# Key-value stage three tiles deep, node-table steps moved, key row and gate exponential reordered

**Profiler page.** The page is one execution under the profiler, slowest core; times in us unless marked ns, Lnnn a source line. Parts: engine busy times, 40 slices in busy tenths (PEclk is TensorE's granted clock), DMA queues, the critical chain, the costliest instruction groups (busy, mean ns, idle before and its releaser), DMA issues.

```text
span 1706.4 us, 36082 instructions
## 1 busy us (share of the span) xinstructions
PE 1446.1 (85%) x11853; PEld 1169.2 (69%) x11853; DVE 1216.5 (71%) x3717; ACT 804.4 (47%) x1817; POOL 672.4 (39%) x817
## 2 busy tenths in 40 slices
PE   4876678999888899998979999897999888479995
PEld 3654458877766677876657887665888777457764
DVE  7456768888576788875768887577777758737774
ACT  6555534444453555443534444453444421146772
POOL 2000055445500345443004555500555523528896
PEclk9859979999999899999979999998999997579998
DMA  5000242112211111122102222300224332464541
GB/s 135 1 25 25 86 143 64 57 55 59 64 41 51 38 57 56 53 61 75 51 7 58 63 59 61 93 10 1 63 63 109 90 47 68 109 197 109 143 110 28
DMA packets 70810, 114.57 MB, mean 67 GB/s; under 512 B 20290, under 2 KB 50822, under 8 KB 70648
## 3 DMA queue, kind: packets, MB, share of 16 engines
q0 software_dynamic: 33936, 68.55, 14.6%
q1 hardware_dynamic: 36712, 43.97, 8.9%
HBM read 97.25 MB, written 17.78 MB: 67 GB/s over the span
## 4 chain that ended last, share of the span: by engine, by line
PE 55%; DVE 21%; ACT 11%; issue 9%; DVEq 1%; POOL 1%; DMA 0%; ACTq 0%; POOLq 0%; SPq 0%
PE PA L1643 24%; PE PH L1643 15%; PE PC L1935 3%; ACT HFB L781 2%; PE PH L1950 1%; ACT HHB L778 1%; DVE ZN L994 1%; DVE HLB L1180 1%; DVE HLB L1596 1%; PE PT L1812 1%; PE PC L1755 1%; PE PT L1713 1%; DVE VL L1100 1%; ACT HFB L746 1%; PE PT L1791 1%
## 5 line engine op out<-in xcount | busy, mean ns | idle before, releaser
L640 POOL DMA_INDIRECT GB<-node_table,IB x400 | 394.6, 987 | 90.1 <-issue 70.5
L1643 PE MATMUL PH<-Z2B,W1H 128*128 128x250 f16 (+2 forms) x1536 | 350.2, 316 | 27.0 <-DVE Z2B L1171 16.7
L638 POOL TENSOR_TENSOR PPAD<-PPAD 128x1 f32<-128x1 f32 x200 | 47.8, 239 | 615.1 <-PE PC L1935 605.9
L1643 PE MATMUL PA<-W2H,HHB 128*125 128x256 f16 (+1 forms) x928 | 254.3, 274 | 1.1 <-ACT ZN L938 0.5
L1643 PE MATMUL PA<-W2H,HLB 128*125 128x256 f16 (+1 forms) x928 | 253.7, 273 | 0.0
L1643 PE MATMUL PA<-W2L,HHB 128*125 128x256 f16 (+1 forms) x928 | 253.7, 273 | 0.0
L1643 PE MATMUL PH<-Z2B,W1L 128*128 128x375 f16 (+2 forms) x768 | 242.2, 315 | 0.0
L1643 PEld LDWEIGHTS PH<-Z2B,W1H 128*128 128x128 f16 x1536 | 142.0, 99 | 116.7 <-issue 29.9
L767 ACT ACTIVATE Z2B<-PT 128x250 f16<-128x250 f32 x100 | 34.4, 379 | 365.5 <-PE PT L1812 365.3
L778 ACT ACTIVATE HHB<-PH,B1C 128x375 f16<-128x375 f32 (+1 forms) x320 | 168.0, 525 | 73.4 <-PE PH L1643 72.3
L1180 DVE TENSOR_TENSOR HLB<-HFB,HHB 128x375 f16<-128x375 f32 (+1 forms) x320 | 150.9, 482 | 27.6 <-ACT HFB L781 27.5
(11 more groups left out here) (311 smaller groups left out, 3486.7 us busy)
## 6 DMA issues: line engine op xcount, KB each, us to landing
AB<-in_L_ffn_w SPq DMA_DIRECT2D x8, 1024.0 KB, 9.1
ZB<-in_L_ffn_w SPq DMA_DIRECT2D x8, 1024.0 KB, 8.6
GB<-node_table,IB POOLq DMA_INDIRECT x400, 2.8
SW<-in_L_mix_W SPq DMA_DIRECT2D x4, 1024.0 KB, 8.4
HHB<-in_L_mix_W SPq DMA_DIRECT2D x4, 1024.0 KB, 5.5
dispatched<-OH POOLq DMA_DIRECT2D x16, 249.9 KB, 6.0
QTB<-dispatched SPq DMA_DIRECT2D x8, 451.5 KB
X<-in_x SPq DMA_DIRECT2D x5, 560.0 KB
```

The lines of the kernel that those rows point to most:

```text
L638: pool.tensor_tensor(PPAD[:, 2 + q:3 + q], PPAD[:, 0:1], PPAD[:, 1:2], ALU.add)
L640: pool.indirect_dma_start(out=GB[:, s, i, :], out_offset=None, in_=TAB, in_offset=bass.IndirectOffsetOnAxis(ap=IB[:, 2 * q + i:2 * q + i + ...
L1643: ins = pe.matmul(o, st(a, c), mv(b, c), start=(start and n == 0), stop=(stop and n == 3 * k - 1), **kw)
```

**Starting point.**

- time, median of 3 runs: 1709.53 us (1707.42 to 1710.19)
- the profiled execution: 1708.43 us, its span 1706.4 us
- PE busy: 1446.1 us (85%)
- DVE busy: 1216.5 us (71%)
- ACT busy: 804.4 us (47%)
- POOL busy: 672.4 us (39%)
- the chain that ended last: PE 55%, DVE 21%, ACT 11%, issue 9%
- key matmuls of the first and last tile (L1746): 124.4 and 1164.3 us

**Task.**

```python
xn = _layernorm(x)                                   # (3125, 256)
x = x + gnn(xn, edges, W, b) + mix(xn[None])[0]      # side by side
x = x + ffn(_layernorm(x))                           # top-1 of 8 experts, capacity

# gnn
out = segment_sum(dinv[src] * dinv[dst] * (xn @ W)[src], dst) + b ; leaky_relu(out, 0.2)

# mix, each of 4 layers
h = layernorm(x, g1, b1)
q = softmax(split(h @ Wq) * scale, axis=-1)          # over the 32 channels of a head
k = softmax(split(h @ Wk) * scale, axis=-2)          # over all 3125 nodes
v = split(h @ Wv)
context = einsum('bhnd,bhne->bhde', k, v)
x = x + einsum('bhnd,bhde->bhne', q, context) @ Wo + bo
h = layernorm(x, g2, b2)
x = x + gelu(h @ W1 + bb1) @ W2 + bb2
```

**Change tried.** Keys and values go in turn into three banks, PA0, PA1 and PH0. EH, EL, VH and VL have three buffers each; the float32 exponential EF keeps two. The context of a tile is taken two tiles behind. The queries of group 0 all go through PH1. The table's steps move: `normal` from two tiles behind to none, ScalarE's `table` to one behind, `table_low` to two, `own` to three on TensorE and four on ScalarE; the degrees are computed at tile 0, and TensorE's third tile waits for them, as they lie in PH0. In later layers the last group's normalisation, transposes and maxima move 3 to 4 tiles later. TensorE makes the next layer's first key row behind the first tile of the last second product (`y`) and not ahead of it. In the gate, ScalarE takes the exponential of group g-1 ahead of the copies of group g. Routing buffers become views of KVH and KVL.

```diff
-    TAB_AT = 2
+    TAB_AT = 0
-    ZS2_AT = range(1, 1 + TG)
-    ZT2_AT = range(3, 3 + TG)
-    ZL2_AT = range(4, 4 + TG)
-    KM2_AT = range(9, 9 + 2 * KD)
+    ZS2_AT = range(5, 5 + TG)
+    ZT2_AT = range(6, 6 + TG)
+    ZL2_AT = range(7, 7 + TG)
+    KM2_AT = range(12, 12 + 2 * KD)
...
+        PKV = (PA[0], PA[1], PH[0])
...
 # ScalarE
-                act.activation(EF[:, b, :], PA[b][0:P, 0:D], ACT.Exp, scale=SCALE / WS).then_inc(exp_done, 1)
-                act.wait_ge(ctx_mm, n + 1)
+                act.activation(EF[:, b, :], PKV[t % 3][0:P, 0:D], ACT.Exp, scale=SCALE / WS).then_inc(exp_done, 1)
+                act.wait_ge(ctx_mm, n)
...
-                table(t - TAB_AT)
-                own(t - TAB_AT - 3)
+                table(t - TAB_AT - 1)
+                own(t - TAB_AT - 4)
...
             for g in range(G):
+                if g >= 1:
+                    gate_exp(g - 1)
                 if g >= 2:
                     act.wait_ge(lg_mm, g - 1)
                 for j in range(TG):
...
-                if g >= 1:
-                    gate_exp(g - 1)
...
 # VectorE
+                dve.sem_inc(deg_mm, 1)
...
-                if t == NT1:
+                if t == NT1 + 1:
                     first_part(0)
-                if t == TAB_AT - 1:
+                if t == 0:
                     degrees()
                 normal(t - TAB_AT)
-                table_low(t - TAB_AT - 1)
+                table_low(t - TAB_AT - 2)
...
 # TensorE, kv
-                pe.wait_ge(vl_done, n + 1)
-                three(PA[b][0:P, 0:2 * D], lambda a, k: Z1[a][:, k, ds(t * P, P)],
+                pe.wait_ge(vl_done, n)
+                three(PKV[t % 3][0:P, 0:2 * D], lambda a, k: Z1[a][:, k, ds(t * P, P)],
...
 # TensorE, body
                 if last:
-                    if not final:
-                        head(l + 1, 0)
                     pe.wait_ge(x2_done, it * TG + 1)
...
                     y(it, j)
+                    if j == 0 and last and not final:
+                        head(l + 1, 0)
...
 # TensorE, keys
+                    if first and t == 2:
+                        pe.wait_ge(deg_mm, 2)
                     kv(l, t, t % 2)
-                    if t in (1, NT1 + 1):
+                    if t in (2, NT1 + 2):
                         open_part(l, int(t > NT1))
-                    if t >= 1:
-                        context(l, t - 1, (t - 1) % 2)
-                    if t == NT1:
+                    if t >= 2:
+                        context(l, t - 2)
+                    if t == NT1 + 1:
                         close_part()
...
-                        q(0, l * G, KQ_AT.index(t))
+                        q(0, l * G, KQ_AT.index(t), (PH[1], PH[1]))
...
+                context(l, T - 2)
+                context(l, T - 1)
                 if first:
                     for t in range(T - TAB_AT - 3, T):
                         own(t)
...
-                context(l, T - 1, (T - 1) % 2)
```

More of the change, by code:

```diff
@@ L181, in build @@
         KR = [sb(f"KR{n}", [128, D], f16) for n in range(2)]
-        VH = sb("VH", [P, 2, KD, 130], f16)
-        VL = sb("VL", [P, 2, KD, 130], f16)
+        VH = sb("VH", [P, 3, KD, 130], f16)
+        VL = sb("VL", [P, 3, KD, 130], f16)
         RS = sb("RS", [128, KD], f32)
@@ L203, in build @@
         EF = HFB[0:P, 0:2 * D].rearrange("p (b d) -> p b d", b=2)
-        EH, EL = [HFB[0:P, (2 + n) * D:(3 + n) * D].bitcast(f16).rearrange("p (b d) -> p b d", b=2) for n in range(2)]
+        EH, EL = [HFB[0:P, 2 * D + n * 3 * D // 2:2 * D + (n + 1) * 3 * D // 2].bitcast(f16).rearrange("p (b d) -> p b d", b=3) for n in range(2)]
         HE = HFB[:, 0:3 * CP].rearrange("p (b n) -> p b n", b=3)
@@ L224, in build @@
         IOC = sb("IOC", [P, EX], f32)
-        IOE = sb("IOE", [P, EX], f32)
         TRI = sb("TRI", [P, P], f16)
@@ L238, in build @@
         OE = OH[0:P, :, :].rearrange("p i n -> p (i n)")[:, 0:T * EX].rearrange("p (t e) -> p t e", e=EX)
-        R1 = sb("R1", [P, 6, T], f32)
-        SIX = sb("SIX", [P, T], i32)
-        PW = sb("PW", [CT_, EX * NCT], f32)
+        tail_f, tail_i = [b[:, :, :, :].rearrange("p k a d -> p (k a d)").bitcast(dt) for b, dt in ((KVH, f32), (KVL, i32))]
+        R1 = tail_f[0:P, 0:6 * T].rearrange("p (n t) -> p n t", n=6)
+        PW = tail_f[0:CT_, 6 * T:6 * T + EX * NCT]
+        SIX = tail_i[0:P, 0:T]
+        TIX = tail_i[0:CT_, T:T + EX * NCT]
         MW = sb("MW", [128, 1], f32)
@@ L245, in build @@
         FLI = sb("FLI", [128, 1], i32)
-        TIX = sb("TIX", [CT_, EX * NCT], i32)
         ST = sb("ST", [P, TG, 6], f32)
@@ L594, in _ @@
             step(pool.iota(IOC[:, :], [[-1, EX]], base=EX, channel_multiplier=0, allow_small_or_imprecise_dtypes=True))
-            step(pool.iota(IOE[:, :], [[CP, EX]], base=0, channel_multiplier=0, allow_small_or_imprecise_dtypes=True))
             step(pool.memset(ON1[:, :], 1.0))
@@ L742, in kv @@
                 act.wait_ge(el_done, n + 1)
-                act.activation(EF[:, b, :], PA[b][0:P, 0:D], ACT.Exp, scale=SCALE / WS).then_inc(exp_done, 1)
-                act.wait_ge(ctx_mm, n + 1)
+                act.activation(EF[:, b, :], PKV[t % 3][0:P, 0:D], ACT.Exp, scale=SCALE / WS).then_inc(exp_done, 1)
+                act.wait_ge(ctx_mm, n)
                 act.wait_ge(exp_done, n + 1)
-                act.activation(EH[:, b, :], EF[:, b, :], ACT.Copy, scale=ES).then_inc(ehk_done, 1)
-                act.activation(VH[:, b, :, 0:128], halves(PA[b][0:P, D:2 * D]), ACT.Copy, scale=1.0 / WS).then_inc(vh_done, 1)
+                act.activation(EH[:, t % 3, :], EF[:, b, :], ACT.Copy, scale=ES).then_inc(ehk_done, 1)
+                act.activation(VH[:, t % 3, :, 0:128], halves(PKV[t % 3][0:P, D:2 * D]), ACT.Copy, scale=1.0 / WS).then_inc(vh_done, 1)
             def mid(l):
@@ L841, in _ @@
                     split(0, t)
-                table(t - TAB_AT)
-                own(t - TAB_AT - 3)
+                table(t - TAB_AT - 1)
+                own(t - TAB_AT - 4)
                 if t == KX_AT:
                     q_exp(0)
-            for t in range(T - TAB_AT, T):
+            for t in range(T - TAB_AT - 1, T):
                 table(t)
-            for t in range(T - TAB_AT - 3, T):
+            for t in range(T - TAB_AT - 4, T):
                 own(t)
@@ L1095, in kv @@
                 dve.wait_ge(exp_done, n + 1)
-                dve.wait_ge(ctx_mm, n + 1)
+                dve.wait_ge(ctx_mm, n)
                 dve.wait_ge(ehk_done, n + 1)
-                dve.scalar_tensor_tensor(EL[:, b, :], EF[:, b, :], ES, EH[:, b, :], ALU.mult, ALU.subtract).then_inc(el_done, 1)
+                dve.scalar_tensor_tensor(EL[:, t % 3, :], EF[:, b, :], ES, EH[:, t % 3, :], ALU.mult, ALU.subtract).then_inc(el_done, 1)
                 dve.wait_ge(vh_done, n + 1)
-                dve.scalar_tensor_tensor(VL[:, b, :, 0:128], halves(PA[b][0:P, D:2 * D]), 1.0 / WS, VH[:, b, :, 0:128],
+                dve.scalar_tensor_tensor(VL[:, t % 3, :, 0:128], halves(PKV[t % 3][0:P, D:2 * D]), 1.0 / WS, VH[:, t % 3, :, 0:128],
                                          ALU.mult, ALU.subtract).then_inc(vl_done, 1)
@@ L1123, in mid, with q_max @@
                 q_max(l * G + 1, 2)
-            def q_max(it, j):
+            def q_max(it, j, banks=PH):
                 n = it * TG + j
                 dve.wait_ge(q_mm, n + 1)
-                pq = PH[j % 2][0:P, 0:D].rearrange("p (h c) -> p h c", h=HEADS)
+                pq = banks[j % 2][0:P, 0:D].rearrange("p (h c) -> p h c", h=HEADS)
                 dve.tensor_reduce(QM[:, j, :], pq, AX.X, ALU.max).then_inc(d_q, 1)
@@ L1404, in _ @@
                 if t in KQ_AT:
-                    q_max(0, KQ_AT.index(t))
+                    q_max(0, KQ_AT.index(t), (PH[1], PH[1]))
                 if t in KN_AT:
                     q_norm(0, KN_AT.index(t))
-                if t == NT1:
+                if t == NT1 + 1:
                     first_part(0)
-                if t == TAB_AT - 1:
+                if t == 0:
                     degrees()
                 normal(t - TAB_AT)
-                table_low(t - TAB_AT - 1)
+                table_low(t - TAB_AT - 2)
                 if PEEL <= t < PEEL + 7:
@@ L1417, in _ @@
                 normal(t)
-            for t in range(T - TAB_AT - 1, T):
+            for t in range(T - TAB_AT - 2, T):
                 table_low(t)
@@ L1444, in keys @@
                     if t in KQ_AT:
-                        q_max(l * G, KQ_AT.index(t))
+                        q_max(l * G, KQ_AT.index(t), (PH[1], PH[1]))
                     if t in KN_AT:
@@ L1745, in kv, with context @@
                 pe.wait_ge(kr_done, l * 3 + part + 1)
-                pe.matmul(PA[b][0:P, 0:D], ONE[:, 0, 0:P], KR[part][:, :], start=False, stop=True,
+                pe.matmul(PKV[t % 3][0:P, 0:D], ONE[:, 0, 0:P], KR[part][:, :], start=False, stop=True,
                           skip_group_check=True).then_inc(kv_mm, 1)
```

(12 more changed lines are left out.)

**Predicted.** It took DVE's 63.0 us, PE close behind, as the first stage's floor and PE as the later stages' bound; 17 - 1 + 8 + 5 = 29 us, lowered to 26 us, gave 1683.5 us, between 1671 and 1698 us in 8 of 10 cases.

**After the run.** Run time went down by 2.5%.

| | before | after |
|---|---|---|
| median of 3 runs | 1709.53 us | 1666.28 us (1664.67 to 1667.15) |
| ratio, 95% interval | | 0.9748 (0.9726 to 0.9770) |
| profiled execution, its span | 1708.43, 1706.4 us | 1666.28, 1664.3 us |

The account below looks back on a forecast made before the run.

Parts of the forecast that it names:

- the sum (26 us): Whole kernel: gains of 17 - 1 + 8 + 5 = 29 us, forecast as 26 us because they partly overlap with waits elsewhere.
- a discount that did not come: Whole kernel: gains partly overlap with waits that appear elsewhere, so 29 us was lowered to 26 us.
- The first stage, forecast at 17 us: First key-value stage: the earlier normal step and third bank let PE and ACT run further ahead, gaining 17 us.
- 1 us for the degrees: First key-value stage: the wait for the degrees before the third tile costs about 1 us.
- TensorE's 28.2 us of waits: First key-value stage: PE's waits of 25.3 and 2.9 us, of which 60%, 17 us, was forecast to go.
- the three later stages, forecast at 8 us: Later key-value stages: already PE's; a third bank fills part of the starting gap, later last-group work unloads first tiles; 8 us.
- the 20.8 us that TensorE's matmuls waited at the context: Three later key-value stages: their share of the 46.1 us that PE waits at the context.
- The fear that VectorE's work would crowd in tiles 7 to 11: Every key-value stage: crowded DVE work helps stop PE; part of the slower case, about 1725 us; slower by over 0.2%: 0.03.
- The key row: Next layer's key row behind the first second product: hides up to 7.3 us of PE's key-maximum waits; 5 us taken.
- The gate's gain, priced at nothing: Gate: the changed order of the exponential and copies was forecast to gain nothing.
- The forecast's slower way: Key-value stages: single-bank queries and crowded DVE work stop PE, 4 us more each, about 1725 us; slower by over 0.2%: 0.03.

**Why the prediction was right or wrong.**

**The main cause of the 43 us was named beforehand, and the time was still outside the range.** The forecast was 1683.5 us, between 1671 and 1698; measured were 1666.28 us. The direction was right, the sum (26 us) was short by 17 us. Of these, 7.0 us lie in the three later key-value stages, 3.8 us in the stretches that hold the key row, 2.9 us in the first stage with its end, and 3 us in a discount that did not come.

**Main cause: the order of the node table's steps in the first key-value stage.** In each tile ScalarE's table step waited for VectorE's normal step at the end of VectorE's work on the same tile, and VectorE's next tile waited for ScalarE: 38.5 us of waits on ScalarE and 30.7 us on VectorE, no engine full. With the table's order alone changed, two banks kept, the kernel took 1691.22 us against 1710.22 us, 19.0 us faster; ScalarE's wait fell to 2.9 us and the first stage from tile 0 to 24 from 84.9 to 71.2 us. With only this order put back, the changed kernel lost 23 us of its 43 (ratio 0.9884 instead of 0.9748). So this order is worth 19 to 23 us, about half of the gain; the third bank, the later places of the last group and the key row make most of the rest.

**The first stage, forecast at 17 us less 1 us for the degrees, was right in mechanism and nearly in size.** It gave 13.3 us between tile 0 and tile 24 and 5.6 us behind it, 18.9 us. The size is in part luck. TensorE's 28.2 us of waits, of which I took 60%, went almost wholly, and new ones came, 11.7 us for the table's low part and 2.8 us, not 1 us, for the degrees. The forecast also credited the third bank, and there it was wrong: with three banks alone the stage became 7.5 us longer (92.5 us), and with the new order of the steps stage and end took 81.5 us with two banks and 80.3 to 82.0 us with three, no clear difference.

**The step that failed most: the three later stages, forecast at 8 us, gave 15.0 us.** I took 8 of the 20.8 us that TensorE's matmuls waited at the context, holding that the stages were TensorE's already, busy 52.6 of 56.5 us in the second one. That window was cut too short: it began 4.3 us behind the stage's first key row and left out nearly all of the stage's longest stop, of 2.65 us. The whole stage took 60.1 us with TensorE busy 53.7 us. Nor do the waits of the matmuls hold the whole of the stops. Counted from the start of one matmul to the start of the next, the stops at the context took 7.4 us of the second stage, where the matmuls' waits say 5.4 us and the weight loads' 9.0 us; in the changed kernel 1.4 us are left, about 1.5 us of other stops came instead, and the stage is 4.5 us shorter. At 486.7 us of the span before, the context's matmul started 0.40 us late and its row shows 0.23 us of this, as the row of the matmul ahead lasts 0.16 us beyond the 0.11 us after which the next one can start. The Trainium skill, Perfetto Trace Analysis, section "Summary: the profiler window per engine type", says that a TensorE row ends at an estimated end. The trace agrees so far as the row of a 256-column matmul lasts 0.27 us where such matmuls start 0.11 us apart.

The parts also overlap little. With three banks alone the three stages took 56.8 us each instead of 60.1, 61.7 and 60.1 us, 11.5 us less in all; in the changed kernel with two banks they took 58.3 us each, 7.0 us less; both together gave 15.0 us. The later places of the last group gave 1.2 us in each stage when the third bank was there. The fear that VectorE's work would crowd in tiles 7 to 11 did not come true in size: the one stop of this kind, for the normalised tile, is 1.7 us. In the third stage 1.6 us are clock: it ran at 0.97 before and at 1.00 after.

**The key row, made behind the first tile of the last second product, was forecast at 5 us and lies in stretches that gave 8.8 us.** The stop that it hides was 1.94 us in each of three layers, 5.8 us. What was left out is the clock behind a stop. In the first layer before, the first tile of the second product behind this stop took 4.8 us at a granted clock of 0.64; the same piece took 3.1 us at 1.00 in the two other layers. That is 1.7 us. In the first layer the first 3.5 us behind the context's transpose also ran at 0.81 before and at 1.00 after, by my estimate from these two numbers 0.7 us. Together these are 8.2 of the 8.8 us. With key row and gate put back, the three stretches grew by 6.5 us, and again one of the three pieces took 4.8 us.

**The clock as a whole was missing from the sum.** Besides the pieces just named, the end of the first stage ran at 0.61 and now runs at 1.00. The Trainium skill, TensorE: Matmul & The Clock Gate, section "What's actually happening", says that the clock is set by how busy the array has been recently. The traces agree in part: the half clock came behind the stop of 1.94 us in one layer, and not behind the same stop in the two others.

**The discount was wrong.** From the sum of 29 us I took 3 us for gains that overlap with waits elsewhere. Nothing was taken back in the layers; only the last 540 us became 1.7 us longer. Of this, 1.5 us lie between the graph convolution's end and the experts (108.0 us before, 109.5 us after). The cause stays open: with the gate's old order in the changed kernel the same stretch took 109.3 us, so the gate does not show as its cause. The gate's gain, priced at nothing, was nothing that can be seen.

**The forecast's slower way, queries in one bank stopping TensorE,** did not happen: in the changed kernel TensorE waits 0.6 us in all for the queries' reads. With three banks and the table's old order it waited 2.6 us for them in the first stage.

The parts add up nearly: the table's order 23 us, banks, places and key row with gate 6 us each when taken out alone, 42 us of 43. Each of these is the difference of two ratios with intervals of some 3 to 4 us to either side, so how the smaller three rank among each other is not shown.

**What to carry to other kernels.**

When two engines alternate on small steps inside one loop, look where each step stands in its engine's program: a step placed at the end of an iteration whose result another engine wants in the same iteration can make a lockstep. Here a third buffer left 35.0 of 38.5 us of these waits, and moving the step one iteration ahead left 2.9 us. Price TensorE's stops from the start of one matmul to the start of the next, less what the same two take without a stop: here the matmuls' waits said too little (5.4 for 7.4 us) and the weight loads' too much (9.0 us). Add what the granted clock loses behind them, and cut the window of a stage at its first instruction. An added buffer can add a wait of its own where it takes the place of something else: here the bank that held the degrees, a wait of 2.8 us.

**What the runs showed of the hardware.**

A stop of TensorE of 1.94 us for the key maximum, the same in the first three layers, was followed by half clock in one of three places in the kernel before and in the changed kernel with the key row put back, and not in the same place: in the first layer in one, in the third in the other; with the table's order alone it was two of three. Matmuls of 256 columns then started 0.21 us apart instead of 0.11 us, and the piece of 3.12 us took 4.79 us. Stretches in which two kernels do the same work can thus differ by 1 to 3 us: the layers' last one, from its context's transpose to the graph convolution's end, took 224.8 us in the changed kernel and 227.1 us with key row and gate put back, though nothing of that lies in it.
